# First attention of a two-layer decoder: P.V with V as the stationary operand, two transposes back

## What was changed

The eight heads of a sequence are multiplied together. V, with a column of ones, is padded to 32 columns and is the stationary operand; for each j the P^T of heads j and j + 4 (2 x 128 columns) is streamed, and the result goes to the PSUM partitions 32j to 32j + 31 of bank 1. ScalarE copies it to SBUF, two transposes bring it back to tokens on partitions, and one reciprocal and one product normalise all eight heads. vaug now lies in the room of sn, and oT in that of hT. All four strings of ORDER are new (left out here).

```diff
-            ch.vaug = part(128, GB, 4, HD0 + 1)
...
+            ch.oT, ch.vaug = ch.hT, ch.sn.rearrange("p b (j d) -> p b j d", d=32)
...
 def a_scores(b, t):
...
-                        pe.wait_ge(*A["o_r"].at(2 * b - 1 + t))
+                        pe.wait_ge(*(A["o_r"].at(b) if t else A["pt_r"].at(2 * b - 1)))
...
-                def a_pv(b, t):
+                def a_pT(b, t):
...
                     last.then_inc(A["pt_ps"].sem, 1)
-                    yield
-                    pe.wait_ge(*A["pt_r"].at(2 * b + t + 1))
-                    for h in range(4 * t, 4 * t + 4):
-                        last = mm(ch.PA[:, t, (h % 4) * 17:(h % 4) * 17 + 17], ch.a_pt[:, h, :], ch.vaug[:, b, h % 4, :],
+                def a_pv(b):
+                    yield
+                    pe.wait_ge(*A["pt_r"].at(2 * b + 2))
+                    for j in range(4):
+                        last = mm(ch.PA[32 * j:32 * j + 32, 1, 0:2 * T], ch.vaug[:, b, j, :], ch.a_pt[:, j::4, :],
                                   start=True, stop=True)
                     last.then_inc(A["pv_ps"].sem, 1)
+                    yield
+                    pe.wait_ge(*A["oT_r"].at(b + 1))
+                    for f in range(2):
+                        last = tp(ch.PA[:, 1, (2 + f) * T:(3 + f) * T], ch.oT[:, f * T:f * T + T], ident)
+                    last.then_inc(A["ob_ps"].sem, 1)
...
+                def a_oT_out(b):
+                    yield
+                    act.wait_ge(*A["pv_ps"].at(b + 1))
+                    f(ch.oT, ch.PA[:, 1, 0:2 * T], ACT.Copy).then_inc(A["oT_r"].sem, 1)
...
                         yield from a_pt_out(b, 0)
+                        yield from a_pt_out(b, 1)
+                        yield from a_oT_out(b)
                         if b + 1 < GB:
                             yield from a_exp(b + 1, 0)
-                        yield from a_pt_out(b, 1)
...
-                def a_heads(b, t):
-                    yield
-                    dve.wait_ge(*A["pv_ps"].at(2 * b + t + 1))
-                    s = ch.PA[:, t, 0:4 * 17].rearrange("p (n d) -> p n d", d=17)
-                    hs = slice(4 * t, 4 * t + 4)
-                    yield from steps.then(v.reciprocal(ch.a_rd[:, hs], s[:, :, 16]))
-                    v.tensor_tensor(ch.a_o[:, b, 64 * t:64 * t + 64].rearrange("p (h d) -> p h d", d=HD0),
-                                    s[:, :, 0:HD0], bc(ch.a_rd[:, hs], HD0), ALU.mult).then_inc(A["o_r"].sem, 1)
+                def a_heads(b):
+                    yield
+                    dve.wait_ge(*A["ob_ps"].at(b + 1))
+                    s = ch.PA[:, 1, 2 * T:4 * T].rearrange("p (n d) -> p n d", d=32)
+                    yield from steps.then(v.reciprocal(ch.a_rd[:], s[:, :, HD0]))
+                    v.tensor_tensor(ch.a_o[:, b, :].rearrange("p (h d) -> p h d", d=HD0),
+                                    s[:, :, 0:HD0], bc(ch.a_rd[:], HD0), ALU.mult).then_inc(A["o_r"].sem, 1)
```

More of the change, by code:

```diff
@@ L61 @@
     "probsT_psum": f"A.pt_ps:{2 * GB} S.anT_ps:3 B.pt_ps:{2 * GB} C.pt_ps:{GB} C.fwT_ps:1",
-    "heads_psum": f"A.pv_ps:{2 * GB} B.o_ps:{2 * GB} C.o_ps:{GB}",
-    "products_psum": f"A.qk_ps:2 A.v_ps:1 A.y_ps:1 A.cnT_ps:1 A.kq_ps:1 A.vw_ps:{GB} "
+    "heads_psum": f"A.pv_ps:{GB} B.o_ps:{2 * GB} C.o_ps:{GB}",
+    "products_psum": f"A.qk_ps:2 A.v_ps:1 A.ob_ps:{GB} A.y_ps:1 A.cnT_ps:1 A.kq_ps:1 A.vw_ps:{GB} "
                      f"C.xk_ps:1 C.xv_ps:1 C.vbd_ps:{len(JT)} S.g_ps:12 B.mg_ps:1 B.up_ps:{NJ} B.dn_ps:{2 * GB} B.k_ps:1 B.v_ps:1 "
@@ L70 @@
     "probsT_ready": f"A.pt_r:{2 * GB} S.anT_r:3 B.pt_r:{2 * GB} C.pt_r:{GB} C.fwT_r:1",
-    "products_out_act": f"A.qT_r:1 A.css_r:1 A.cnT_r:1 A.vw_r:{GB} C.xk_r:1 C.xv_r:1 B.mt_r:1 B.relu_r:{NJ} B.v_r:1 B.vw_r:{2 * GB} C.xq_r:1",
+    "products_out_act": f"A.qT_r:1 A.oT_r:{GB} A.css_r:1 A.cnT_r:1 A.vw_r:{GB} C.xk_r:1 C.xv_r:1 B.mt_r:1 B.relu_r:{NJ} B.v_r:1 B.vw_r:{2 * GB} C.xq_r:1",
     "gates_ready": "S.gate_r:12",
@@ L81 @@
     "slots_ready": "S.h_r:3",
-    "residual_ready": f"A.o_r:{2 * GB} S.x2_r:1 B.w2_r:1 B.x3_r:{2 * GB} B.x4_r:{2 * GB} C.y0_r:1 C.y_r:{2 * GB}",
+    "residual_ready": f"A.o_r:{GB} S.x2_r:1 B.w2_r:1 B.x3_r:{2 * GB} B.x4_r:{2 * GB} C.y0_r:1 C.y_r:{2 * GB}",
     "products_out_dve": f"A.kT_r:1 A.v_r:1 A.cve_r:1 A.cn_r:1 A.kq_r:1 C.xvl_r:1 C.kbd_r:1 C.vbd_r:{len(JT)} B.k_r:1 B.q_r:{H1}",
@@ L105 @@
     "pe": (
[L106 to L110, removed]
+        "aaawbabccaabcbddabbadaccbcabcabdadadcbcabcbbdcacddbacdbcdbaadacdbbcdbaadccdcabaabaddadbccaabbbaabadd"
@@ L111 @@
+        "cbbccabbcbadcdddaccdbccbcaddaabaddcdbcbbadbcdacbadccdcaddbadbcaadabccbdbabdbcacacdbccdaddbcadbaacdac"
+        "bdabdcbbcbdcccdaabddaaacbaabdaabcbbaadbbaaaabaaaabbcddbbbaacbbccbbccbccacaabcccaccdccccbbddbdaabbaab"
+        "ccddbdbbdbdddbddbdddbbaadaacaaccdaccbdcbccbccacdbaccacddcddbddbbddcaddaddaddacbcdacdabddcbacdbbaacda"
+        "ccbdacddbbdbccbcacdadaddbbcbcacdadabdbcbcaacadbbdbccdacaaaddbdbbababdcbdccdcdcdcd"
     ),
     "act": (
-        "waabbaabbcabcbbcacacbbwwwwbdacacdwadcbdcdacbbdbaadbbcbaaaccaaadcdccbbcdaccababccbdacaabbbbbaddccacbc"
@@ L114 @@
-        "bcabdacdbdcaddcdbbcbabdbdccdbcacbacadbddddbacadcdcadbabdcbbabddaddcdcccdacdabdaadbabbbbbdbdbdbbbcddc"
-        "caccaccaaccadaacdddccdddbdddbddaaaaaccbbbbdbcbccdcccbcdddabdadbcdcdbbbaacaabdaabacdbcaabdbdadacbacdd"
-        "cbbadacacdbdcbaadcacbaccaddcaaddad"
+        "waabcbaaadcbdabbcaacwwwwcbwabbcadcdadbbacdbcdbdacccdbddaadcaabbadaaaccbbbbbdcdabcacdcaccddbdbddaabca"
+        "aacbbdcbadbbadaccbacbddccddbaadcbaacdacdbbdcbababdaccacbcdcdbddbcaadcbacadadcdbbdbbccbccddcaddaaaaab"
+        "aadabbbaaabbbbbbcdbbaccccccccacccdbddbdcdddddddbbbaaacaaadbbbacdcbccaccbabddcddadaddccabddbcbacadcdd"
@@ L117 @@
+        "abbccabadcdbadbccbadacdbbdccadabdcbacdbddc"
     ),
     "pool": (
-        "abcadbabbacccdbaddbbacaccabcdddbacdbcdabdbbcbbaccdacbadcdddcaadbcadbbcabcdadbacdbacacdad"
+        "abcdaaabcbbdccddabacabdcbdcadbcdabcdabcdabacaabadbbabccccbdcddddabcadbacdbcadbcadbcadbcd"
     ),
     "dve": (
-        "aaawwbabwbwcbcdcdadwcadbbaaaabbbbwcaabbcbbccaaccbbbbaaccawcacbwbdwbwbbababwbccdddccaaaaaadbdbbbbccdd"
-        "aabadabcdcacccbcaacccdcadcddcacaacaaaabbbbadbbdddbccccbaccadccdadadbbaaaabbccbbbcbcaddddbdbcccbcbabd"
@@ L124 @@
[L124 to L128, removed]
@@ L129 @@
-        "acacccaddcdcdacacdacacacacacdadadacdadadcdcdcdcdcdcdacaaaadadadadadadadadadadadadaddddd"
+        "aawawwwbabbcwbcdcddacwadaaabacbbbbadabcccccbbaadwwadacddcwbwbdwbbcccdadacaaaaddbbbbbdabdaacacccacbbc"
+        "babddadbcdcadccdbcbadadbdadacadacaabbbbdcbbdbbaadaacccacacaacbcbdcdbdbdabbabdbdaddacacccbabccdbdcbcb"
+        "ddadabdddaaccaaacadccdbbddcdbbaabdbbabacacccbadbdccccbbdbdaadddadacbcacacacadcdbbdddbbaadcbabcababcc"
+        "aadadcacccddabbdddbdbcbcbbabcdbccabaaacacacacaaabdcadbdbdbbbbbbbbdddddaaaaaaaabaaaaaaaaaaacdabbabcbc"
@@ L130 @@
+        "cccbcbcbcbccbbbbcaaabbbbbbbcacbccccdcdcdddcdcdcdcdccbccdcbccaabcaabcbbdbbbdbdddddddddddaddddddcddaca"
+        "cacaacacadbcbcbcbbbbdaaacddccdcdcbcdcdbbddaaaaadddadcddbcdcadbbbbddcbaaaacccacbdcddddcdbbbbabacdccca"
+        "cadddbdbdcbcbacacddadadbbbcbccacadadabdadbbbcacacabcaaaacaaabababdbdbdbdbcbabcbdbabcacacacacadcadbda"
+        "cdbdcbdcbdbdadbdadbdcbabababababdbcbabcbcdcdcdcdcdcdcdcdcdcdcdcdcdcdcdd"
     ),
@@ L481, in thread_a @@
                         yield from a_scores(b, 1)
-                        yield from a_pv(b, 0)
+                        yield from a_pT(b, 0)
                         if b + 1 < GB:
                             yield from a_scores(b + 1, 0)
-                        yield from a_pv(b, 1)
+                        yield from a_pT(b, 1)
+                        yield from a_pv(b)
                     yield from a_proj()
@@ L1306, in thread_a @@
                         yield from a_soft(b, 1)
-                        yield from a_heads(b, 0)
                         if b + 1 < GB:
                             yield from a_soft(b + 1, 0)
-                        yield from a_heads(b, 1)
+                        yield from a_heads(b)
                     yield
-                    dve.wait_ge(*A["o_r"].at(2 * GB))
+                    dve.wait_ge(*A["o_r"].at(GB))
                     yield from a_norm(1, ch.a_o, ch.a_xn)
```

## What the kernel has to compute

```python
def _L0_attn_ref(hidden_states, Wq, bq, Wk, bk, Wv, bv, Wo, bo, ..., ln_w, ln_b):
    ...                                                # q, k, v: (b, 8, s, 16)
    scores = jnp.einsum('bhqd,bhkd->bhqk', q, k) / jnp.sqrt(jnp.float32(HD))
    attn = jax.nn.softmax(scores, axis=-1)
    half = HEADS // 2
    v1 = jnp.concatenate([v[:, :half], v[:, :half]], axis=1)
    v2 = jnp.concatenate([v[:, half:], v[:, half:]], axis=1)
    out1 = jnp.einsum('bhqk,bhkd->bhqd', attn, v1)
    out2 = jnp.einsum('bhqk,bhkd->bhqd', attn, v2)
    lam = lam1 - lam2 + LAMBDA_INIT
    attn_out = out1 - lam * out2
    ...                                                # norm over the 128 features, then Wo
```

## The kernel as it stood

| | before |
|---|---|
| time, median of 3 runs (lowest, highest) | 374.49 us (372.13, 375.25) |
| time span of the profiled execution, slowest core | 372.1 us |
| spans of the eight cores | 363.2 to 372.1 us |
| mean granted clock of the slowest core (core 2) and of the fastest (core 3) | 0.902, 0.937 |
| PE, DVE, ACT, POOL busy | 331.5, 264.6, 186.5, 84.7 us |
| share of the chain that ended last | PE 62%, DVE 19%, ACT 10% |

### One profiled run, no edit

How to read it: one execution, slowest core, us unless ns; L and a number is a source line. 1 busy time by engine, 2 the same in 40 slices (tenths; PEclk the granted TensorE clock), 3 DMA queues, 4 the chain that set the end, 5 groups by cost and what they waited for, 6 DMA issues and landing times.

```text
span 372.1 us, 5983 instructions; the slowest of 8 cores (363.2 to 372.1 us)
## 1 busy us (share of the span) xinstructions
PE 331.5 (89%) x1991; PEld 260.9 (70%) x1998; DVE 264.6 (71%) x1045; ACT 186.5 (50%) x601; POOL 84.7 (23%) x120
## 2 busy tenths in 40 slices
PE   0989999998989779799999999999999898778884
PEld 0665785865768568688899999879797785565531
DVE  4754356554787687688889976778576678898887
ACT  2165553245455768777636542164665674442210
POOL 1431011321020300201515341011022145534100
PEclk9985565559868999899999999999999999999999
DMA  7970000000000000000000000000000000000001
GB/s 195 312 252 3 0 0 0 2 0 1 2 0 1 3 0 2 1 1 3 0 2 3 0 2 2 1 2 1 2 0 2 0 4 0 0 3 0 0 3 56
DMA packets 3943, 7.96 MB, mean 21 GB/s; under 512 B 447, under 2 KB 2555, under 8 KB 3784
## 3 DMA queue, kind: packets, MB, share of 16 engines
q1 hardware_dynamic: 3480, 6.48, 5.8%
q10 hardware_dynamic: 432, 1.10, 1.1%
HBM read 7.05 MB, written 0.52 MB: 20 GB/s over the span
## 4 chain that ended last, share of the span: by engine, by line
PE 62%; DVE 19%; ACT 10%; issue 3%; POOL 2%; DMA 2%; POOLq 0%; SPq 0%; DVEq 0%
PE PM L598 7%; PE PM L441 6%; PE PM L428 6%; PE PM L626 4%; PE PM L638 4%; PE PM L658 3%; DVE xc L1560 3%; PE PM L561 2%; PE PM L562 2%; PE PM L560 2%; PE PM L436 2%; PE PM L533 2%; PE PM L530 2%; ACT b_p L844 2%; PE PM L472 2%
## 5 line engine op out<-in xcount | busy, mean ns | idle before, releaser
L598 PE MATMUL PM<-wdn,m_h 128*128 128x128 f32 x256 | 32.2, 276 | 0.2
L598 PEld LDWEIGHTS PM<-wdn,m_h 128*128 128x128 f32 x256 | 30.4, 192 | 1.1 <-issue 0.7
L844 ACT ACTIVATE b_p<-PM,a_nm 128x128 f32<-128x128 f32 x64 | 17.7, 386 | 22.6 <-DVE a_nm L1271 22.6
L952 ACT ACTIVATE m_h<-PM 128x512 f32<-128x512 f32 x32 | 19.0, 597 | 17.5 <-PE PM L562 16.8
L441 PEld LDWEIGHTS PM<-m_h,b_p 128*128 128x128 f32 x128 | 21.8, 261 | 7.4 <-issue 6.0
L428 PE MATMUL PM<-m_h 64*128 64x512 f32 x32 | 25.2, 1092 | 0.0
L978 ACT ACTIVATE b_p<-PM,b_nm 128x128 f32<-128x128 f32 x64 | 22.6, 378 | 4.3 <-DVE b_nm L1435 4.2
L1142 POOL TENSOR_TENSOR m_h<-m_h 128x512 f32<-128x512 f32 x16 | 17.1, 1074 | 29.8 <-ACT m_h L952 29.8
L1407 DVE SCALAR_TENSOR_TENSOR xc<-PM,m_w,xc 128x128 f32<-128x128 f32 x56 | 18.9, 345 | 6.2 <-PE PM L598 5.4
L441 PE MATMUL PM<-m_h,b_p 128*128 128x17 f32 x128 | 22.2, 317 | 0.7 <-ACT b_p L852 0.6
L1560 DVE SCALAR_TENSOR_TENSOR xc<-PM,m_h,xc 128x128 f32<-128x128 f32 x64 | 20.2, 345 | 2.5 <-PE PM L778 1.6
(11 more groups left out here) (266 smaller groups left out, 935.4 us busy)
## 6 DMA issues: line engine op xcount, KB each, us to landing
vbd<-in_L_ffn_w_up_dram SPq DMA_DIRECT2D x2, 512.0 KB
wdn<-in_L_ffn_w_down_dram SPq DMA_DIRECT2D x1, 1024.0 KB
late<-in_late_dram SPq DMA_DIRECT2D x1, 728.0 KB
m_h<-in_x_dram SPq DMA_DIRECT2D x4, 128.0 KB, 6.7
vbd<-in_L_attn_Wq_dram SPq DMA_DIRECT2D x1, 512.0 KB
wo<-in_L_attn_Wo_dram SPq DMA_DIRECT2D x1, 512.0 KB
fw<-in_L_ffn_expert_w_dram SPq DMA_DIRECT2D x1, 512.0 KB
out_dram<-xc SPq DMA_DIRECT2D x4, 128.0 KB, 1.9
```

The lines of the kernel that those rows point to most:

```text
L598: last = mm(ch.PB[:, f, (e % 4) * 128:(e % 4) * 128 + 128], ch.m_h[:, 2 * e + k, b * T:b * T + T], wdn[:, 2 * e + k, :], start=(k == 0), s ...
L844: last = f(ch.a_p[:, h, :], ch.PA[:, t, (h % 4) * T:(h % 4) * T + T], ACT.Exp, scale=HD0 ** -0.5, bias=ch.a_nm[:, h:h + 1])
L952: f(ch.m_hj[:, j, :], ch.PB[:, j % 2, :], ACT.Relu).then_inc(B["relu_r"].sem, 1)
```

## Forecast, written ahead of the run

TensorE was taken to set the pace in the first attention, about 20 to 103 us. Of 12 us TensorE time saved a third was taken as lost, so 374.5 - 8 = 366.5 us, between 358 and 376.

## On the chip

Run time went down by 11.7%.

The changed kernel takes 330.51 us, the median of four runs (327.69 to 330.94), against 374.33 us before: a ratio of 0.883, with a 95% interval of 0.876 to 0.890. It is 44 us faster. The eight cores end at 322.1 to 328.9 us (363.2 to 372.1 before), with mean granted clocks of 0.967 to 0.993 (0.902 to 0.937 before).

The account below looks back on a forecast made before the run.

Parts of the forecast that it names:

- The price of the old product: First attention: 64 P.V products cost the loading of 128 columns, not streaming 17; all are busy 22.2 us.
- The overlap of the four strips: First attention: four column strips run side by side; with transposes a sequence costs 1.5 us (low clock), 0.8 (high).
- with half of the sequences at each clock: First attention: four sequences at the low clock, four at the high one, saving 12 us of TensorE time.
- the sum: First attention: 4 x 2.15 + 4 x 0.9 = 12 us TensorE time saved, of which 8 us reach the end.
- I take a third of the saving as lost: First attention: the longer way back, with copy and transposes, delays the next second scores; 8 of 12 us remain.
- 8 x (1.68 - 0.8) = 7 us: First attention, high clock: a sequence costs TensorE about 0.8 us against 1.68 before, for eight sequences.
- The strongest way to the slower side: First attention: strips do not overlap, 2 us more on TensorE, kernel near 378 us; slower by over 1% had chance 0.16.

## Afterwards

### Why the prediction named the right direction and less than a fifth of the gain

The prediction was 366.5 us, in a range of 358 to 376; the kernel took 330.5 us. The forecast gain was 8 us, the measured one 44. The main cause of the outcome is the new order of the work. With the new way of computing the heads kept, and only the order strings of before put in its place, fitted by hand to the new pieces, the kernel took 364.3 us against 330.5. With the old way of computing put into the new order it took 347.8 us against 374.3. The order is worth 26 to 34 us; the new product brings 10 us in the old order and 17 us in the new one. Neither figure is of the strings alone: the 34 us hold what the hand-made fit loses, and the 26 us hold the regrouped pieces, an earlier release of the next scores and one normalising step in place of two.

- **The price of the old product was read rightly.** The prediction took it to be the loading of 128 columns and not the streaming of 17. With 68 streamed columns eight passes in a row took 1.11 us at the high clock where they had taken 1.07, and 1.98 at the low one where they had taken 1.89.
- **The overlap of the four strips was forecast rightly, and its size nearly.** 0.55 us for a sequence at the high clock and 1.1 at the low one were expected; 0.64 and 1.01 were measured. Four products in a row would have taken 4 x 0.43 = 1.72, and where two sequences stand in a row the second four add only 0.43. The Trainium skill, page "TensorE: Matmul & The Clock Gate", section "Measured speedup vs the span model", has 2.38 times for three column strips of a longer stream; 1.72 / 0.64 = 2.7 times for four agrees in kind.
- **The first step that failed: "with half of the sequences at each clock".** The clock was taken as a condition that the change finds, while the change acts on it. Before, TensorE was busy 10.00 of 10 us at 0.50, the 1.2 GHz level, in 40 to 50 us. With nothing altered but 68 streamed columns instead of 17 (and where VectorE reads them), the same stretch ran at 1.00, the 2.4 GHz level, on five of eight cores; the mean span of a core fell by 9 us, and the best of five executions took 358.2 us instead of 374.3. In the new order 64 streamed columns took 339.4 us against 347.8 with 17. So products that load 128 columns to stream 17 fill the engine in the profile and here favour the low clock, and every other matmul near them pays: the median score pass took 1057 ns before and 679 after. The same page, section "What's actually happening", says that the default state is throttled and that activity releases the throttle, and counts as activity how busy the engine has been. The traces agree in part. In the kernel after, TensorE was busy for 2.53 of the 4 us before 38 us, and from 38 to 43 us its clock was 0.50. But the first 5 us of a trace, without any matmul, stand at 1.00, and before the change the clock was 0.50 while TensorE was busy 10.00 of 10 us; there the measurement decides.
- **The second and larger one: the order stood in no term of the sum.** The diff replaces all four order strings, and the prediction gave that neither a price nor a place among the risks. The two runs at the head of this section price it at 26 to 34 us. By span times granted clock, mean of the cores (the span as if all had run at full clock), the kernels in the old order need 337 to 343 us and those in the new one 320 to 326, whatever product they use. Part of it is seen: with the same computation TensorE is idle for 51.5 us in the old order and 35.4 in the new one. The new order also loses less clock (span minus that figure) with either product: 22.2 us against 32.0 with the old one, 6.0 against 18.2 with the new one. Which of its moves matter was not tried, and the old order carried over to the new pieces by hand may be worse than the best one of its kind.
- **"I take a third of the saving as lost" was too mild for the old order and beside the point for the new one.** In the old order the new product waited 5.0 us for the copies of P^T, where the old one had waited 0.6, and TensorE's idle time rose from 40.6 to 51.5 us; at full clock that kernel would need 4.5 us more than before (341.2 against 336.7), and by this account only the smaller loss of clock (18.2 against 32.0 us) made it 10 us faster. That it landed at 364.3 us, near the 366.5 forecast, is luck: the terms are others than those of the sum. In the new order the packed product is 8.9 us faster than the old product with 64 streamed columns, close to the 8 x (1.68 - 0.8) = 7 us that the prediction had for the high clock.
- **The strongest way to the slower side, strips in a row, did not come about,** by the 0.64 us above.

### What to carry to other kernels

Where TensorE is fully busy at a granted clock of 0.5, look at what it does there: here products that load a full array of weights for 17 streamed columns favoured the low clock for everything around them, and a cheap trial is to stream more columns of data that lie at hand (8 to 9 us here). When a diff brings a new order beside a new computation, give the order a term of its own, as large as the idle time and the lost clock allow (here 40.6 us idle and 36.5 us lost over the whole span of the slowest core), and widen the range by it. A product with few outputs in a row can be turned round and packed into strips, if the four chains can be ordered so that the longer way back is hidden.

### What the runs showed of the hardware that was not expected

- Eight float32 passes with 128 stationary columns take 1.07 us with 17 streamed columns and 1.11 us with 68 at the high clock, 1.89 and 1.98 us at the low one, as the profile models their ends; the kernel became faster with the added columns, by 9 us in the mean of the cores.
- TensorE, busy 10.00 of 10 us by the profile, ran at 0.50 to 0.60 on all eight cores in 40 to 50 us; with more columns streamed, five cores were busy for 8.9 to 9.0 of 10 us there at 1.00, and three still 10.00 at 0.50 or 0.51.
- The low clock has more than one forerunner here: with no such product in the kernel it still fell to 0.54, behind 10 us in which TensorE was busy for 6.31.
- Four products into the four strips of 32 output partitions took 0.64 us together at the high clock where one full-width product of the same stream took 0.43, and 1.01 us at the low clock; a second four right behind them added 0.43 us.
